# Absolute values on ScalarE, the low parts ahead of the division and one wo addition in the attention of a hybrid block

## The chip, the cores and the metric

The kernel runs on one core of one Trainium2 chip. The metric is device time in microseconds (us) of one execution. The engines are named as in the profile: PE (TensorE, with its weight loads as PEld), DVE (VectorE), ACT (ScalarE), POOL (GpSimd) and SP (SyncE, which issues plain DMAs).

## The reference

Input: 8 x 512 = 4096 rows of 128 numbers. Four parts follow each other, each with a layernorm ahead of it and a residual: a first block `attn_a` (products of cosines, a small feed-forward net), a mixture of eight experts, a linear attention `attn_b`, and the experts again. What is changed lies in the attention:

```python
def _phi(x, rf, m):
    norms_sq = jnp.sum(x * x, axis=-1, keepdims=True)
    proj = jnp.einsum('bhtd,md->bhtm', x, rf)
    scale = jnp.exp(-norms_sq * 0.5) / math.sqrt(m)
    return jnp.concatenate([jnp.cos(proj), jnp.sin(proj)], axis=-1) * scale
...
Q, K, V = (heads(wq), heads(wk), heads(wv))
Qf = _phi(Q, rf, m)
Kf = _phi(K, rf, m)
KV = jnp.einsum('bhnd,bhnv->bhdv', Kf, V)
QKV = jnp.einsum('bhnd,bhdv->bhnv', Qf, KV)
K_sum = jnp.sum(Kf, axis=2)
Z = jnp.maximum(jnp.einsum('bhnd,bhd->bhn', Qf, K_sum)[..., None], 1e-06)
out = (QKV / Z).transpose(0, 2, 1, 3).reshape(B, T, D)
return out @ wo.T
```

There are 16 heads of 8 numbers and 32 random features for each. The sines and cosines are taken of 16 x 32 = 512 projections of each row, for keys and for queries.

## The kernel before, in words

The 4096 rows are eight groups of 512 (four tiles of 128 rows). In the attention each group passes through four stages, and the program is a pipeline over steps n = -1 to 10: step n works on the front part of group n+1 (`head`), the features of group n (`feat`), the tail of group n-1 (`tail`), and the late part of group n-2 (`late`). So n = -1 has a front part alone, n = 0 no tail, n = 1 no late part, n = 2 to 6 have all four, n = 7 has no front part, n = 8 and 9 have tail and late part or the late part alone. Each engine has its own `attention_step`, a list of instructions in program order that is written out by hand; an engine runs its list strictly in order, and the engines meet through semaphores (the dictionary `S`). Nothing else sets the order.

The stages, with the names in the profile. Some tiles share memory with older ones, so that the profile names them by the older name.

- Front part: experts' results are added to the group's rows `x_all` (DVE L1262), statistics (L1214, L1222) and POOL's inverse root give a layernorm that ACT applies (L707, profile name ct). PE transposes it into PSUM bank TB (L1428). ACT copies the transposed rows rounded to the matmul's type into `xt_part[..][0]` (L700, semaphore axt), and DVE writes the low parts, what the rounding left, into `xt_part[..][1]` (L1375, semaphore xt_lo). Products with such rows are three matmuls, high by high, high by low, low by high.
- Angles: four units for each group, each 128 x 1024: units 0 and 1 are the keys' (matmuls L1592), units 2 and 3 the queries' (L1594). PE writes a unit's projections, in turns, to PSUM `F`. DVE rounds them to whole turns (`round_`, L1242) and takes the difference (`less`, L1248) into `ang` (profile name pair). DVE then takes the absolute value of the angles (`absolute`, L826, an AND of the bits) into `ang_abs`. ACT takes the sine of `ang` (L722) and the cosine as a sine of the absolute value (L724). Unit 0 of a group is done at the end of the step of its front part, units 1 to 3 in the next step.
- q, k, v of the front part's rows: four products (L1433 to L1435), each read by ACT (squares L755, values L756). From the squares DVE sums the norms (L1294) and ACT takes the exponential (L731), which needs a table load, as does the next sine after it.
- Features: PE multiplies the key features by the values (L1649), ACT copies the result, kvt (L700, hid<-TA).
- Tail: DVE masks kv (L1288), PE multiplies by the query features (L1619), ACT copies numerator and denominator (L734, L735), DVE works out the scale and multiplies, the division (L1361, `att`, profile name hid). PE transposes att (L1428 into TA), ACT copies it (L700, att_t, profile name w2t), and PE multiplies by wo (L1682 into TB).
- Late part: DVE adds wo's product to the rows, one instruction for each of four tiles (L1278), takes statistics, POOL the root, ACT normalises into row_buf (L707); then the router of the next experts chooses two experts for each row (`choose_next`, twelve small DVE instructions laid between others), and POOL sends the rows out by indirect DMAs (L488).

ACT's list in a full step is: normalise the late rows; exponential; copies of numerator and denominator; copy of the router's transposes; units 1 and 2; normalise the front rows; copy of kvt; copy of the transposed front rows; unit 3; copy of att; the four squares and values; unit 0 of the next group. PE's list around the change: unit 0 (front), transposes of att, four q, k, v products, wo's product.

Of the kernel before, what the change touches and what calls it, by code (L numbers as in the profile page):

```python
# [20 lines left out]
ALU = mybir.AluOpType  # L21
ACT = mybir.ActivationFunctionType
AX = mybir.AxisListType
F32 = mybir.dt.float32
# [4 lines left out]
P = 128  # L29
GT = 4  # L30
# [64 lines left out]
def build(nc, x_in, fw1, fb1, fw2, fb2, gamma1, beta1, gamma2, beta2, wq, wk, wv, wo, rf, wr, ew1, ew2, out):  # L95
# [31 lines left out]
    with ExitStack() as ctx:  # L127
# [45 lines left out]
        x_all = sb("x_all", [P, NT, C])  # L173
# [6 lines left out]
        def halves(n):  # L180
# [24 lines left out]
        xt_part = [[sb(f"xt_part{q}{n}", [P, GN], F32R) for n in range(2)] for q in range(2)]  # L205
# [62 lines left out]
        ang = [pairs[1][q][:, :, :, :].rearrange("p a b c -> p (a b c)") for q in range(2)]  # L268
        ang_abs = [pairs[2][q][:, :, :, :].rearrange("p a b c -> p (a b c)") for q in range(2)]
# [14 lines left out]
        kvt = [hid[0][:, 3, :].rearrange("p (a c) -> p a c", a=4), hid[1][:, 0, :].rearrange("p (a c) -> p a c", a=4)]  # L284
        num_s, den_s, att = [hid[1][:, n, :].rearrange("p (t c) -> p t c", t=GT) for n in (1, 2, 3)]
# [3 lines left out]
        kvm = q_split_mem[:, :, :, :].rearrange("p q t n -> p (q t n)").bitcast(F32).rearrange("p (a j v) -> p a j v", a=4, j=NJ)  # L289
# [55 lines left out]

        S = {name: sem("att_" + name) for name in (
            "var_h", "rstd_h", "var_t", "rstd_t", "ax", "axt_psum", "axt", "xt_lo", "qkv_psum", "qkv_used", "nrm", "scale", "vk", "krep",
            "proj_psum", "ang", "abs", "feat", "kvt_psum", "kvt", "kv_psum", "kvm", "num_psum", "num", "numt_psum", "att",
            "attt_psum", "attt", "wo_psum", "xf", "xft_psum", "xft", "logit_psum", "logit_read", "wo_used",
            "y_used", "picked", "rank_psum", "rank_read", "slots")}  # L350

# [276 lines left out]
        def _(act):  # L628
            a = nc.scalar.activation
# [81 lines left out]
            def attention_step(b, head, feat, tail, late):  # L711
                h, t_, l_ = b.plus(1), b.plus(-1), b.plus(-2)

                def unit(bb, u):

                    kind, half, r = u // 2, u % 2, u % 2
                    if kind == 0:
                        dst = [kfeat[bb.q][:, 2 * half:2 * half + 2, sc, :] for sc in range(2)]
                    else:
                        dst = [qfeat[bb.q][:, sc, 2 * half:2 * half + 2, :] for sc in range(2)]  # L720
                    act.wait_ge(S["ang"], bb.k(u, 4))
                    a(dst[0], ang[r].rearrange("p (a b) -> p a b", a=2), ACT.Sin, scale=TWO_PI)  # L722
                    act.wait_ge(S["abs"], bb.k(u, 4))
                    a(dst[1], ang_abs[r].rearrange("p (a b) -> p a b", a=2), ACT.Sin, bias=half_pi[:, 0:1], scale=-TWO_PI)\  # L724
                        .then_inc(S["feat"], 1)

# [37 lines left out]
        def _(dve):  # L764
# [443 lines left out]
            def attention_step(b, head, feat, tail, late):  # L1208
# [41 lines left out]
                def absolute(bb, u):  # L1250

                    dve.wait_ge(S["ang"], bb.k(u, 4))
                    magnitude(ang_abs[u % 2], ang[u % 2]).then_inc(S["abs"], 1)

                def add_expert(s, tok):

                    x_h = x_all[:, h.tile():h.tile() + GT, :]
                    if s == 0:
                        dve.wait_ge(y_in_loaded[h.q], h.turns(16 * SLOTS))
                    else:  # L1260
                        step.after(tok)
                    ins = v.tensor_tensor(x_h, x_h, y_in[h.q][:, s, :, :], ALU.add)  # L1262
                    if s == 1:
                        ins.then_inc(S["y_used"], 1)
                        dve.wait_ge(S["y_used"], h.n())
                        return None
                    return MARK(ins)
# [5 lines left out]
                r = None  # L1273
                if late:
                    dve.wait_ge(S["wo_psum"], l_.n())
                    for t in range(GT):
                        rows_t = x_all[:, l_.tile() + t, :]
                        ins = v.tensor_tensor(rows_t, rows_t, T_B[:, t * P:(t + 1) * P], ALU.add)  # L1278
                    ins.then_inc(S["wo_used"], 1)
                if late:  # L1280
                    dve.wait_ge(S["wo_used"], l_.n())
                    l_tok = aggregate("t", stats_of("t", l_))
# [54 lines left out]
                if tail:  # L1337
# [16 lines left out]
                    step.after(t_tok)  # L1354
                    t_tok = MARK(v.tensor_tensor(zq[:, 0, :, :], zq[:, 2, :, :], q_scale[t_.q][:, :, :], ALU.mult))
                    r = choose_next(6, r)
                    if feat:
                        absolute(b, 3)
                    r = choose_next(7, r)
                    step.after(t_tok)  # L1360
                    v.tensor_tensor(att.rearrange("p t (h d) -> p t h d", h=H),  # L1361
# [3 lines left out]
                elif feat:  # L1365
                    less(3, tok)
                    v.tensor_scalar(q_scale[b.q][:, :, :], scl[:, :, 0:H], 1.0 / M, None, ALU.mult)
                    absolute(b, 3)
                if late and not tail:
                    for part in range(2, 8):  # L1370
                        r = choose_next(part, r)
                r = choose_next(8, r)
                if head:
                    dve.wait_ge(S["axt"], h.n())
                    v.tensor_tensor(xt_part[h.q][1][:, :], H_B[:, :], xt_part[h.q][0][:, :].bitcast(F32), ALU.subtract)\  # L1375
                        .then_inc(S["xt_lo"], 1)
                    r = choose_next(9, r)
                    tok = round_(h, 0, not feat)
                    r = choose_next(10, r)
                    less(0, tok)  # L1380
                    r = choose_next(11, r)
                    absolute(h, 0)
                elif late:
                    for part in range(9, 12):
                        r = choose_next(part, r)
# [329 lines left out]
```

## Time and profile before

| | |
|---|---|
| median of 3 runs | 754.59 us (751.73 to 756.32) |
| profiled execution | 757.34 us, span of its instructions 755.6 us |
| PE busy | 497.8 us (66% of the span), weight loads 384.2 us |
| DVE busy | 447.4 us (59%) |
| ACT busy | 357.8 us (47%) |
| POOL busy | 392.4 us (52%) |
| mean granted clock of TensorE | 0.844 |

Rows of a timeline give start, duration, engine, line, operation, output and inputs, and in brackets the idle time of that engine just before with what ended it. Rows of the chain of waits give start, duration and what the end of the program hung on. The profile's line numbers are those of the kernel before.

### The profile page before, as it was taken

The page shows a single profiled execution, that of the slowest core. Times are in us where ns is not written, and L with a number is a line of the kernel's source. Part 1 is how long each engine was busy: PE and PEld are TensorE (multiplying, and loading weights), DVE is VectorE, ACT ScalarE, POOL GpSimd, SP SyncE. Part 2 cuts the span into 40 slices and gives each one's busy share as a digit, 9 for nine tenths or more (in the row PEclk, how much of TensorE's full clock was granted, in tenths as well). Part 3 has the DMA queues.
Part 4 walks back from the last instruction along what each step waited for, and adds up shares of the span by engine and source line. Part 5 has one row for each costly group of instructions (what it writes and reads, how often), then busy time and mean ns, then how long its engine had stood idle before and what let it go on. Part 6 is the DMA issues. An engine that isn't in the chain of part 4 may idle for free.

```text
span 755.6 us, 10769 instructions
## 1 busy us (share of the span) xinstructions
PE 497.8 (66%) x3472; PEld 384.2 (51%) x3475; DVE 447.4 (59%) x1608; ACT 357.8 (47%) x579; POOL 392.4 (52%) x491
## 2 busy tenths in 40 slices
PE   0037678281203999995478888889964139999950
PEld 0015345161203999994354565646642129999940
DVE  3775788634601454553489999999963504554525
ACT  3204777353101454551397877877751114645510
POOL 4521424877773677765011225644554735777650
PEclk9999588585555999998699999999976559999985
DMA  7992000111111334342200000100000113343319
GB/s 189 420 429 94 0 1 6 39 43 34 54 54 48 95 103 137 109 123 69 81 29 29 29 29 30 55 16 19 30 30 29 54 49 89 105 140 106 95 43 332
DMA packets 33628, 65.50 MB, mean 87 GB/s; under 512 B 7592, under 2 KB 17072, under 8 KB 31536
## 3 DMA queue, kind: packets, MB, share of 16 engines
q1 hardware_dynamic: 22672, 39.22, 15.2%
q0 software_dynamic: 10912, 25.74, 10.9%
q8 instruction: 21, 0.34, 0.2%
q14 instruction: 23, 0.19, 0.1%
HBM read 28.45 MB, written 36.49 MB: 86 GB/s over the span
## 4 chain that ended last, share of the span: by engine, by line
PE 42%; DVE 22%; POOL 11%; issue 10%; ACT 8%; DMA 4%; SPq 2%; POOLq 0%; DVEq 0%
PE TB L1442 16%; POOL xs_dram L488 8%; PE F L1433 4%; PE F L1435 4%; PE F L1434 4%; PE TA L1428 3%; DVE pair L1248 2%; PE F L1592 2%; ACT pair L641 2%; ACT sm L641 1%; PE TB L1682 1%; DVE x_all L1262 1%; PE TA L1649 1%; DVE ct L988 1%; DMA w_nat<-in_L_attn_a_b 1%
## 5 line engine op out<-in xcount | busy, mean ns | idle before, releaser
L554 POOL DMA_INDIRECT y_dram<-pair,scatter_idx x128 | 128.6, 1005 | 56.4 <-issue 41.7
L1442 PE MATMUL TB<-ew,hid 128*128 128x128 f32 x1024 | 119.6, 275 | 0.0
L1442 PEld LDWEIGHTS TB<-ew,hid 128*128 128x128 f32 x1024 | 116.9, 192 | 0.4 <-ACT hid L690 0.4
L690 ACT ACTIVATE hid<-F 128x1024 f32<-128x1024 f32 x64 | 65.7, 1027 | 88.7 <-PE F L1435 88.7
L821 DVE CAST xt_part<-TA 128x512 fp32r<-128x512 f32 x32 | 22.1, 692 | 124.2 <-PE TA L1428 124.2
L488 POOL DMA_INDIRECT xs_dram<-features,slot_idx x64 | 65.1, 1017 | 24.2 <-issue 19.3
L488 POOL DMA_INDIRECT xs_dram<-row_buf,slot_idx x64 | 63.9, 999 | 20.9 <-issue 20.9
L1428 PE MATMUL TA<-ident,pair 128*128 128x128 f32 x128 | 20.2, 282 | 60.9 <-DMA pair<-xs_dram,gather_all 60.9
L1433 PE MATMUL F<-xt_part,ew_part 128*128 128x512 f32 x128 | 54.8, 428 | 3.0 <-DVE xt_part L822 3.0
L1435 PE MATMUL F<-xt_part,ew_part 128*128 128x512 f32 x128 | 51.9, 406 | 0.0
L1434 PE MATMUL F<-xt_part,ew_part 128*128 128x512 f32 x128 | 51.4, 402 | 0.0
L1428 PEld LDWEIGHTS TA<-ident,pair 128*128 128x128 f32 x128 | 16.5, 145 | 65.2 <-DMA pair<-xs_dram,gather_all 61.1
L1242 DVE TENSOR_SCALAR pair<-F 128x1024 f32<-128x1024 f32 x32 | 38.8, 1214 | 9.2 <-PE F L1592 8.0
L687 ACT ACTIVATE half_tanh<-meta 128x4 f32<-128x4 f32 x32 | 6.7, 209 | 77.9 <-DVE meta L1144 76.8
L1162 DVE TENSOR_TENSOR pair<-TB,weight 128x512 f32<-128x512 f32 x32 | 22.1, 692 | 34.0 <-PE TB L1442 33.8
L549 POOL DMA_INDIRECT pair<-xs_dram,gather_idx x28 | 27.3, 974 | 27.4 <-DVE gather_idx L1146 20.1
L1248 DVE TENSOR_TENSOR pair<-F,pair 128x1024 f32<-128x1024 f32 x32 | 38.8, 1212 | 0.2
L1649 PE MATMUL TA<-features,pair 128*32 128x256 f32 x512 | 31.0, 396 | 11.6 <-issue 7.0
L724 ACT ACTIVATE features<-pair,half_pi 128x1024 f32<-128x1024 f32 x32 | 36.5, 1141 | 0.0
L611 POOL TENSOR_TENSOR pair<-hid,order_key 128x512 f32<-128x512 f32 x8 | 11.7, 1460 | 47.0 <-ACT order_key L731 47.0
L722 ACT ACTIVATE features<-pair 128x1024 f32<-128x1024 f32 x32 | 33.8, 1057 | 4.3 <-DVE pair L1248 4.2
L1592 PE MATMUL F<-ew_part,xt_part 128*128 128x512 f32 x96 | 28.6, 429 | 7.8 <-ACT xt_part L700 5.5
(307 smaller groups left out, 1233.8 us busy)
## 6 DMA issues: line engine op xcount, KB each, us to landing
xs_dram<-features SPq DMA_DIRECT2D x16, 1056.0 KB, 23.6
ew<-in_L_ffn_W SPq DMA_DIRECT2D x32, 256.0 KB, 3.1
y_in<-y_dram SPq DMA_DIRECT2D x16, 256.0 KB, 2.9
features<-y_dram SPq DMA_DIRECT2D x16, 256.0 KB, 5.4
x_all<-in_L_attn_a_x SPq DMA_DIRECT2D x8, 256.0 KB, 6.2
y_dram<-pair,scatter_idx POOLq DMA_INDIRECT x128, 2.2
out_dram<-x_all SPq DMA_DIRECT2D x8, 256.0 KB, 6.2
xs_dram<-features,slot_idx POOLq DMA_INDIRECT x64, 2.3
```

The lines of the kernel that those rows point to most:

```text
L488: g.indirect_dma_start(xs_dram[:, :], bass.IndirectOffsetOnAxis(idx[:, k:k + 1], 0), row, None).then_inc(signal, 16)
L554: g.indirect_dma_start(y_dram[:, :], bass.IndirectOffsetOnAxis(scatter_idx[s][:, t:t + 1], 0), expert_out[s][:, t, :], None).then_inc(scat ...
L690: a(hid[s][:, 2 * half:2 * half + 2, :], F[:, 2 * half:2 * half + 2, :], ACT.Gelu).then_inc(eh_ready, 1)
L1242: return MARK(v.tensor_scalar(dst, src, ROUND, ROUND, ALU.add, ALU.subtract))
L1248: v.tensor_tensor(dst, src, dst, ALU.subtract).then_inc(S["ang"], 1)
L1428: ins = tr(dst[:, t * P:(t + 1) * P], src(t), ident[:, :])
L1433: mm(dst, w[0], x[0], start=True, stop=False)
L1434: mm(dst, w[1], x[0], start=False, stop=False)
L1435: return mm(dst, w[0], x[1], start=False, stop=True)
L1442: ins = mm(dst[:, t * P:(t + 1) * P], hidden(c, t), w(c), start=(t == 0 and c == 0 and not onto), stop=(t == GT - 1 and c == 3))
L1592: ins = mm(F[:, c, :], rows_in[:, chunk], wkf_part[w_part][:, :], **flags)
L1649: ins = mm(H_A[j * VW:(j + 1) * VW, a * 2 * P:(a + 1) * 2 * P].rearrange("p (s c) -> p s c", s=2), vk[b.q][:, a, t, j * VW:(j + 1) * VW], ...
```

## The change

Three edits, all in the attention.

1. The absolute values of units 0 and 3 are taken by ACT (`ACT.Abs`) between its sine and its cosine, which waits for them through a new semaphore; those of units 1 and 2 stay on DVE.
2. In steps with a tail and a front part, DVE writes the low parts ahead of the division of att, two places earlier. There the absolute value of unit 3 is gone too.
3. wo's product is added to the rows by one DVE instruction over four tiles, not by four.

```diff
                     a(dst[0], ang[r].rearrange("p (a b) -> p a b", a=2), ACT.Sin, scale=TWO_PI)
-                    act.wait_ge(S["abs"], bb.k(u, 4))
+                    if u in (1, 2):
+                        act.wait_ge(S["abs"], bb.k(u - 1, 2))
+                    else:
+                        a(ang_abs[r], ang[r], ACT.Abs).then_inc(S["abs_act"], 1)
+                        act.wait_ge(S["abs_act"], bb.k(u // 3, 2))
                     a(dst[1], ang_abs[r].rearrange("p (a b) -> p a b", a=2), ACT.Sin, bias=half_pi[:, 0:1], scale=-TWO_PI)\
...
+                def low_part():
+
+                    dve.wait_ge(S["axt"], h.n())
+                    v.tensor_tensor(xt_part[h.q][1][:, :], H_B[:, :], xt_part[h.q][0][:, :].bitcast(F32), ALU.subtract)\
+                        .then_inc(S["xt_lo"], 1)
...
-                    for t in range(GT):
-                        rows_t = x_all[:, l_.tile() + t, :]
-                        ins = v.tensor_tensor(rows_t, rows_t, T_B[:, t * P:(t + 1) * P], ALU.add)
-                    ins.then_inc(S["wo_used"], 1)
+                    rows_l = x_all[:, l_.tile():l_.tile() + GT, :]
+                    v.tensor_tensor(rows_l, rows_l, T_B[:, :].rearrange("p (t c) -> p t c", t=GT), ALU.add).then_inc(S["wo_used"], 1)
...
                     r = choose_next(6, r)
-                    if feat:
-                        absolute(b, 3)
+                    if head:
+                        low_part()
                     r = choose_next(7, r)
...
                     v.tensor_scalar(q_scale[b.q][:, :, :], scl[:, :, 0:H], 1.0 / M, None, ALU.mult)
-                    absolute(b, 3)
...
                 if head:
-                    dve.wait_ge(S["axt"], h.n())
-                    v.tensor_tensor(xt_part[h.q][1][:, :], H_B[:, :], xt_part[h.q][0][:, :].bitcast(F32), ALU.subtract)\
-                        .then_inc(S["xt_lo"], 1)
+                    if not tail:
+                        low_part()
                     r = choose_next(9, r)
                     tok = round_(h, 0, not feat)
                     r = choose_next(10, r)
                     less(0, tok)
                     r = choose_next(11, r)
-                    absolute(h, 0)
```

On DVE, in step n = 3, from the scale of the division (eq) over the division (hid) and the low parts (xt_part) to the addition of wo's product (x_all); pair_1 and pair_0 are the angles of units 3 and 0. Before:

```order
L1355 TENSOR_TENSOR eq<-eq,masked 128x64
L844 TENSOR_REDUCE top<-rest 128x4
L826 TENSOR_SCALAR pair_1<-pair_1 128x1024
L846 TENSOR_TENSOR is_top<-rest,top 128x32
L1361 TENSOR_TENSOR hid<-TA,eq 128x512
L848 TENSOR_TENSOR key<-is_top,bonus 128x32
L1375 TENSOR_TENSOR xt_part<-TB,xt_part 128x512
L850 TENSOR_REDUCE code<-key 128x4
L1242 TENSOR_SCALAR pair_0<-F 128x1024
```

The same place after the change (line numbers are those of the changed file):

```order
L1363 TENSOR_TENSOR eq<-eq,masked 128x64
L848 TENSOR_REDUCE top<-rest 128x4
L1262 TENSOR_TENSOR xt_part<-TB,xt_part 128x512
L850 TENSOR_TENSOR is_top<-rest,top 128x32
L1369 TENSOR_TENSOR hid<-TA,eq 128x512
L852 TENSOR_TENSOR key<-is_top,bonus 128x32
L854 TENSOR_REDUCE code<-key 128x4
L1246 TENSOR_SCALAR pair_0<-F 128x1024
```

The low parts stand where the absolute value of unit 3 stood, ahead of the division instead of behind it, and the absolute value is gone.

On ACT, in step n = 3, from the copy of the transposed front rows (xt_part) over unit 3 (pair_1) to the copy of att (w2t) and the first square. Before:

```order
L700 ACTIVATE xt_part<-TB 128x512
L722 ACTIVATE features<-pair_1 128x1024
L724 ACTIVATE features<-pair_1,half_pi 128x1024
L700 ACTIVATE w2t<-TA 128x512
L755 ACTIVATE hid<-TA 128x256
```

And after:

```order
L700 ACTIVATE xt_part<-TB 128x512
L722 ACTIVATE features<-pair_1 128x1024
L726 ACTIVATE pair_1<-pair_1 128x1024
L728 ACTIVATE features<-pair_1,half_pi 128x1024
L700 ACTIVATE w2t<-TA 128x512
L759 ACTIVATE hid<-TA 128x256
```

One instruction of 128x1024 has come between sine and cosine, ahead of the copy of att and of the squares. The same stands in unit 0 at the end of the step. The number of table loads on ACT is the same in both programs, 23 in the whole program text.

## Rows read from the trace of the kernel before

**Rows 1.** Windows n = 0, n = 3: busy PE, PEld, DVE, ACT, POOL; clock; DMA

```profile
376.00:396.50 20.50, 16.00 (x117) 11.15 (x116) 16.87 (x28) 19.16 (x29) 3.41 (x4) 0.92 0.09 26
...
443.80:468.60 24.80, 20.90 (x178) 14.11 (x177) 23.23 (x69) 19.47 (x33) 13.23 (x15) 1.00 0.14 44
```

**Rows 2.** The chain of waits at the end of step n = 3

```profile
460.42 0.74 PE F L1592 x2
461.16 0.45 PE TA L1428 x4
461.63 0.60 ACT w2t L700
...
464.08 0.91 PE TB L1682 x8
```

**Rows 3.** Timeline of step n = 3: ACT's late rows, then DVE and ACT around unit 3

```profile
444.64 1.65 ACT L707 ACTIVATE row_buf<-x_all,shift_a,rstd_a 128x128 f32<-128x128 f32 x4 [2.47 <-POOL shift_a L596]
...
457.98 0.60 ACT L700 ACTIVATE xt_part<-TB 128x512 fp32r<-128x512 f32 x1 [0.27 <-PE TB L1428]
...
458.27 0.70 DVE L826 TENSOR_SCALAR pair<-pair 128x1024 int32<-128x1024 int32 x1
458.47 1.05 ACT L722 ACTIVATE features<-pair 128x1024 f32<-128x1024 f32 x1
...
458.99 0.68 DVE L1361 TENSOR_TENSOR hid<-TA,eq 128x512 f32<-128x512 f32 x1
459.42 1.14 ACT L724 ACTIVATE features<-pair,half_pi 128x1024 f32<-128x1024 f32 x1
...
459.69 0.68 DVE L1375 TENSOR_TENSOR xt_part<-TB,xt_part 128x512 fp32r<-128x512 f32 x1
...
461.63 0.60 ACT L700 ACTIVATE w2t<-TA 128x512 f32<-128x512 f32 x1 [1.08 <-PE TA L1428]
...
465.01 0.88 DVE L1278 TENSOR_TENSOR x_all<-x_all,TB 128x128 f32<-128x128 f32 x4 [0.25 <-PE TB L1682]
```

**Rows 4.** Timeline: ACT's waits in n = 0 (sine 2, first square) and n = 1 (num)

```profile
384.92 1.06 ACT L722 ACTIVATE features<-pair 128x1024 f32<-128x1024 f32 x1 [0.34 <-DVE pair L1248]
...
392.19 0.39 ACT L755 ACTIVATE hid<-TA 128x256 f32<-128x256 f32 x1 [0.29 <-PE TA L1435]
...
400.96 0.60 ACT L734 ACTIVATE hid<-TA 128x512 f32<-128x512 f32 x1 [2.65 <-PE TB L1619]
```

**Rows 5.** Timeline: unit 0 on PE (n = 1); ACT's copy of att in n = 1, 6, 7

```profile
410.84 1.68 PE L1592 MATMUL F<-ew_part,xt_part 128*128 128x512 f32 x6 [0.69 <-ACT xt_part L700]
...
412.99 0.60 ACT L700 ACTIVATE w2t<-TA 128x512 f32<-128x512 f32 x1 [0.22 <-PE TA L1428]
...
535.60 0.60 ACT L700 ACTIVATE w2t<-TA 128x512 f32<-128x512 f32 x1 [0.23 <-PE TA L1428]
...
557.66 0.58 ACT L700 ACTIVATE w2t<-TA 128x512 f32<-128x512 f32 x1
```

**Rows 6.** Timeline of DVE: wo's product and statistics (n = 1), a dependent pair (n = 8)

```profile
416.37 0.88 DVE L1278 TENSOR_TENSOR x_all<-x_all,TB 128x128 f32<-128x128 f32 x4 [0.60 <-PE TB L1682]
...
417.41 0.87 DVE L1214 BATCH_NORM_STATS2 stats_a<-x_all 128x6 f32<-128x128 f32 x4 [0.16 <-DVE x_all L1278]
...
572.54 0.19 DVE L844 TENSOR_REDUCE top<-logit 128x4 f32<-128x32 f32 x1
572.77 0.19 DVE L846 TENSOR_TENSOR is_top<-logit,top 128x32 f32<-128x32 f32 x1
```

**Rows 7.** The clock in n = 6: timelines of L1649 and its follower, and windows

```profile
526.81 5.35 PE L1649 MATMUL TA<-features,pair 128*32 128x256 f32 x64 [1.39 <-issue]
...
532.21 0.60 ACT L700 ACTIVATE hid<-TA 128x512 f32<-128x512 f32 x1 [1.08 <-PE TA L1649]
...
551.46 3.66 PE L1649 MATMUL TA<-features,pair 128*32 128x256 f32 x64 [1.47 <-issue]
...
528.00:530.00 2.00, 2.00 (x25) 1.22 (x21) 2.00 (x7) 2.00 (x4) 1.39 (x3) 0.50 0.00 0
```

More of the change, by code:

```diff
@@ L347, in build @@
             "var_h", "rstd_h", "var_t", "rstd_t", "ax", "axt_psum", "axt", "xt_lo", "qkv_psum", "qkv_used", "nrm", "scale", "vk", "krep",
-            "proj_psum", "ang", "abs", "feat", "kvt_psum", "kvt", "kv_psum", "kvm", "num_psum", "num", "numt_psum", "att",
+            "proj_psum", "ang", "abs", "abs_act", "feat", "kvt_psum", "kvt", "kv_psum", "kvm", "num_psum", "num", "numt_psum", "att",
             "attt_psum", "attt", "wo_psum", "xf", "xft_psum", "xft", "logit_psum", "logit_read", "wo_used",
```

## The prediction

> **What bounds the kernel now.** I read the page first. Its slices and its chain of waits split the 755.6 us into a first block, two expert phases whose chain is one PE line after the other, and between them the attention, from about 361 to 600 us; the diff touches the attention alone. I then read the attention step by step. The code runs steps n = -1 to 10 (front part of group n+1, features of group n, tail of n-1, late part of n-2); n = 0 and n = 3 are in [rows 1]. A middle step lasts 24.8 us with DVE busy 23.2, PE 20.9 and ACT 19.5; in n = 0 ACT is busy 19.2 of 20.5. So in the middle DVE is nearly full and at the start ACT is.
>
> Busy time does not say which wait ends last, so next came the chain of waits in n = 3 [rows 2]. A step is a ring. From the addition of wo's product (L1278) DVE is most of the chain: statistics, mask, norms, three angle units, up to the division (L1361) and the low parts of the transposed rows (L1375). Then come the rows shown: the last two matmuls of the next unit 0, which need those low parts; the transposes of att; ACT's copy of them (L700, w2t); ACT's squares and PE's q, k, v in turn; wo's product; the addition again.
>
> The timeline of that stretch [rows 3] shows who waits. DVE's third absolute value (458.27, 0.70) stands ahead of division (458.99) and low parts (459.69), and ACT, done with cosine 3 at 460.56, is idle 1.08 before its copy at 461.63. This is the wait that the change takes away. The same idle is 1.06, 1.08, 1.06 and 1.08 us in n = 2 to 5. But it is a wait of the very engine that is given more to do.
>
> **The change part by part.** PE, POOL and SP keep the same instructions in the same order; only DVE's and ACT's change.
>
> *Absolute values off DVE.* Sixteen (units 0 and 3 of eight groups), some 0.70 each here, go. Unit 3's stood in the ring in n = 2 to 5; unit 0's (the end of a step) is followed by the addition of wo's product, which in n = 3 waits for PE anyhow, so that one is worth nothing.
>
> *Low parts ahead of the division.* In n = 3 the copy that they need (axt) ends at 458.58 [rows 3]; DVE would be free for them at 458.27, where its absolute value started. They would run 458.6 to 459.3, and the division to 460.0. PE's six matmuls of unit 0 then run without a break (1.68 us, as in n = 1 [rows 5]) to 460.3 and the transposes, 0.45, to about 460.8. By itself this would let ACT copy att at 460.8, not 461.63: 0.83 us a step, in four steps. DVE waits there for axt for 0.3 us, with choose parts, division and round of unit 0 behind it, and these are all early enough.
>
> *Absolute values on ACT.* No row shows one on ACT. The nearest is the sine on the same tile with plain scale, 1.05 us (458.47 [rows 3]), followed after 0.95 by the cosine, that is 0.1 before the sine ends, since nothing lies between. The new instruction must end, and its semaphore be seen, before the cosine starts. A dependent instruction on DVE starts 0.04 after the end of the one it needs (572.54 + 0.19 to 572.77) [rows 6]. So sine to absolute value 0.95, absolute value to cosine 1.05 + 0.04: the cosine comes e = 1.09 us later. Bounds: 0.95 (pipelined like the sine, no wait seen) to 1.14 + 0.16 = 1.30 (duration of the cosine, and DVE's longest such wait, before L1214). I take 1.09, by the nearest row.
>
> What e costs is e less the room that ACT had behind that cosine: its recorded idle there plus 0.1, as a queued instruction starts that much before the end of the one ahead.
> - Unit 0 at the end of n = -1: ACT goes on through exponential and sine and cosine 1 without a stop to sine 2, which waits 0.34 for DVE [rows 4]: 1.09 - 0.44 = 0.65.
> - Unit 3 in n = 0: the squares wait 0.29 for PE [rows 4]: 0.70.
> - Unit 0 in n = 0 and later: covered by the idle of 2.65 before the copy of num in n = 1 [rows 4] and of 2.47 before row_buf in n = 3 [rows 3] (2.47 to 2.8 in the six steps n = 2 to 7): nothing. Without that cover it would be 1.09 each.
> - Unit 3 in n = 1: the copy of att waits 0.22 [rows 5]: 0.77.
> - Unit 3 in n = 2 to 5: idle 1.06 to 1.08, so -0.08 each, -0.3 in all: ACT takes up the whole 0.83 that the reordering gives, but for a rest.
> - Unit 3 in n = 6: idle only 0.23 [rows 5], because PE ran slower there (below): 0.76.
> - Unit 3 in n = 7: the copy at 557.66 starts as cosine 3 ends [rows 5], no room: 1.09.
>
> Sum: 0.65 + 0.70 + 0.77 - 0.3 + 0.76 + 1.09 = +3.7 us. With e at 0.95 and 1.30 (nine places): +2.4 and +5.6.
>
> *wo added in one instruction.* Four of 128x128 take 0.88 together and the statistics start 0.16 after [rows 6]. One of 128x512 with a PSUM operand takes 0.68 (division). 0.20 saved, in each of eight late steps (n = 2 to 9); each stands on the chain (DVE waits for PE just before it, and statistics and POOL's root follow), so -1.6. Bounds: 0.1 to 0.3 a step, an estimate for an instruction 0.1 slower or faster than the division.
>
> So +3.7 - 1.6 = +2.1 us. The profiled execution took 757.34 us with its span of 755.6, so it would take 759.4; the median of the runs is 754.59, 2.75 under it, so I forecast 754.6 + 2.1 = 756.7 us. Three runs of before spread from 751.73 to 756.32, so about 1% (7.5 us) is what a measurement tells from no change.
>
> *A rule against this change.* The trace has the absolute value at 0.70 on DVE and a pass of that size on ACT at 1.05 [rows 3]. The Trainium skill (ScalarE: Activation LUTs, Rules for kernel authors) says of simple elementwise work (relu, max, add) to use VectorE, not ScalarE, as it is faster per element there. The rows agree on the durations; the rule would have the change lose wherever ACT's time counts, which at its fullest is the first rival; by the rows the idle decides, step by step, and the sum stays.
>
> **The rivals.**
> 1. *Slower: ACT becomes the bound of every step.* If no idle covered any of the sixteen units, 16 x 1.09 - 1.6 = +15.8, 770 us. For it: ACT nearly full in n = 0 [rows 1]. Against: a middle step would have ACT busy 19.5 + 2.2 = 21.7 of 24.8, and the idle before row_buf stands in every one. It decides only if the chain through ACT grows over these 2.5 us. A stronger form, a table load around each absolute value, needs loads that the order with the change doesn't have (23 on ACT before, 23 after). Chance 0.03, both together.
> 2. *Slower by a little: TensorE's clock falls in more steps.* In n = 6 the 64 matmuls of L1649 took 5.35 us against 3.66 in n = 7 [rows 7]: the granted clock was 0.50 (1.2 GHz) from 528 to 530. ACT's copy of kvt then waited 1.08 for PE; in n = 3 ACT had only a wait of 0.27 at this place, before the copy of axt [rows 3]. The 0.8 between them went into ACT's idle before the copy of att, 0.23 for 1.08; after the change that idle is used up, and the 0.8 lands on the chain. One such step is in my sum (0.76 for -0.08). If PE's new gaps brought it into the four others, 4 x 0.84 = +3.4: 754.6 + 5.5 = 760.1. Against: PE has about the same gaps as before. Chance 0.15.
> 3. *A gain: DVE's relief comes through.* If ACT's addition cost far less than e (under 0.3, so that PE's transposes set the copy), -0.83 x 4 - 1.6 = -4.9: 749.7. Against: the sine of that size takes 1.05, and the cosine 1.14 [rows 3]. Chance 0.05.
> 4. *No change.* With e at 0.95 and no fall of the clock in n = 6: 2.4 - 0.84 - 1.6 = 0, 754.6. Chance 0.15.
>
> **How the numbers follow.** The forecast itself, +0.5 to +4.5, has 0.62. Its costs' bounds (2.4 to 5.6, less 2.4 to 0.8) give 754.6 to 759.4; with 2 us on either side for the spread of runs, and part of rival 2, I give 752.6 to 760.6. Faster by over 1% (under 747) needs more than rival 3: 0.02. Slower by over 1% (over 762.1) is rival 1 and rival 2 at its worst with a high e: 0.05. Within 1%: 0.93.
>
> **What would show it.** In the profile after: ACT's new line at about 1.05 us, sixteen times, with the cosine 1.09 behind its start; in n = 2 to 5 ACT without idle from sine 2 to the copy of att, that copy as late after the start of the copy of axt as before (457.98 to 461.63 in n = 3, 3.65 us), and DVE now idle at the addition of wo's product for 1 us or more instead of 0.25; n = 1 and n = 7 longer by 0.6 to 1 us; the six matmuls of unit 0 in one run; the addition at 0.68. Wrong would be: ACT still idle before that copy, the cosine more than 1.3 behind the absolute value, an added table load, an addition of 0.9 or more, or L1649 over 5 us in several middle steps.

## The result, and the profile after

The changed kernel takes a median of 758.24 us (20 runs, 754.55 to 760.15), beside 755.21 for the kernel before on the same chip (20 runs, 751.73 to 757.99). The ratio is 1.0032, with a 95% interval of 1.0016 to 1.0048, or +2.4 us (1.2 to 3.6) on 755.2. That is within 1%; the forecast was +2.1. (The two medians themselves differ by 3.0.) The profiled execution took 760.15 us, the slowest of the 20, with a span of 758.4; that is 2.8 us more in both than the one of before.

The page of after: busy time of each engine (its part 1), and the chain that ended last by engine (part 4).

```profile
PE 498.3 (66%) x3475; PEld 384.3 (51%) x3475; DVE 436.4 (58%) x1568; ACT 373.0 (49%) x595; POOL 386.1 (51%) x491
...
PE 42%; DVE 17%; ACT 15%; POOL 11%; issue 8%; DMA 4%; SPq 1%; POOLq 0%; DVEq 0%
```

Before, DVE was busy 447.4 us and ACT 357.8, and the chain had 22% on DVE and 8% on ACT. So 11.0 us left DVE, 15.2 came to ACT, and the chain went the same way. The groups of instructions by line show the new one, between 360 and 600 us:

```profile
L726 ACT ACTIVATE pair<-pair 128x1024 f32<-128x1024 f32 x16 | 16.8, 1052 | 0.0
```

Sixteen absolute values of 1.05 us, and none ever waits for data: they run wherever ACT's own sequence puts them. What that does to a middle step is seen in the timeline of after, step n = 3 (the answer to [rows 3], first ACT, then PE, then DVE):

```profile
448.46 1.65 ACT L707 ACTIVATE row_buf<-x_all,shift_a,rstd_a 128x128 f32<-128x128 f32 x4 [1.20 <-POOL shift_a L596]
...
461.80 0.60 ACT L700 ACTIVATE xt_part<-TB 128x512 fp32r<-128x512 f32 x1 [0.27 <-PE TB L1433]
462.29 1.05 ACT L722 ACTIVATE features<-pair 128x1024 f32<-128x1024 f32 x1
463.24 1.05 ACT L726 ACTIVATE pair<-pair 128x1024 f32<-128x1024 f32 x1
464.32 1.15 ACT L728 ACTIVATE features<-pair,half_pi 128x1024 f32<-128x1024 f32 x1
465.38 0.57 ACT L700 ACTIVATE w2t<-TA 128x512 f32<-128x512 f32 x1
...
462.45 1.68 PE L1597 MATMUL F<-ew_part,xt_part 128*128 128x512 f32 x6 [0.69 <-ACT xt_part L700]
...
462.43 0.69 DVE L1262 TENSOR_TENSOR xt_part<-TB,xt_part 128x512 fp32r<-128x512 f32 x1 [0.26 <-ACT xt_part L700]
...
463.13 0.69 DVE L1369 TENSOR_TENSOR hid<-TA,eq 128x512 f32<-128x512 f32 x1
...
468.69 0.69 DVE L1287 TENSOR_TENSOR x_all<-x_all,TB 128x512 f32<-128x512 f32 x1 [1.48 <-PE TB L1687]
469.53 0.87 DVE L1218 BATCH_NORM_STATS2 stats_a<-x_all 128x6 f32<-128x128 f32 x4 [0.16 <-DVE x_all L1287]
```

The absolute value starts 0.95 behind the sine, the cosine 1.08 behind the absolute value. The low parts (462.43) now start as soon as the copy axt has ended, and PE's six matmuls of unit 0 run without a break. But the copy of att, which was idle 1.08 before, now has no idle: it starts 3.58 after the copy axt (3.65 before). The idle went over to DVE, which waits 1.48 at the addition of wo's product (0.25 before). The addition takes 0.69 for 0.88. The idle before row_buf, which covers unit 0's absolute value, fell from 2.47 to 1.20 (448.46).

The chain of waits of after in n = 3 (start, length, engine, tensor and line of each piece) answers to [rows 2], where PE's unit 0 and transposes stood at this place:

```profile
461.80 0.60 ACT xt_part L700
462.40 0.95 ACT features L722
463.35 0.95 ACT pair L726
464.30 0.02 issue
464.32 1.15 ACT features L728
465.48 0.48 ACT w2t L700
```

The windows of after (columns as in [rows 1]) show step n = 3 and two stretches of 2 us in n = 1 and n = 2:

```profile
444.50:468.70 24.20, 20.56 (x178) 14.21 (x178) 21.94 (x63) 21.38 (x36) 12.29 (x14) 1.00 0.13 41
...
408.00:410.00 2.00, 2.00 (x24) 0.96 (x20) 1.97 (x4) 2.00 (x5) 0.81 (x2) 0.50 0.00 0
432.00:434.00 2.00, 2.00 (x24) 0.85 (x23) 1.97 (x7) 1.76 (x2) 1.21 (x2) 0.50 0.01 4
```

In the middle step DVE (21.94) and ACT (21.38) are now level, each with less than 3 us to spare. And TensorE's granted clock is 0.50, the level of 1.2 GHz, in n = 1 and n = 2, where in before it fell in n = 6 [rows 7]. The timeline of after has the 64 feature matmuls (L1654, L1649 before) and their follower in n = 1, n = 2 and n = 3:

```profile
406.84 5.35 PE L1654 MATMUL TA<-features,pair 128*32 128x256 f32 x64 [2.13 <-ACT features L728]
431.81 5.20 PE L1654 MATMUL TA<-features,pair 128*32 128x256 f32 x64 [1.43 <-ACT features L728]
456.70 3.66 PE L1654 MATMUL TA<-features,pair 128*32 128x256 f32 x64 [1.37 <-issue]
...
412.25 0.60 ACT L700 ACTIVATE hid<-TA 128x512 f32<-128x512 f32 x1 [1.58 <-PE TA L1654]
437.10 0.60 ACT L700 ACTIVATE hid<-TA 128x512 f32<-128x512 f32 x1 [1.20 <-PE TA L1654]
460.96 0.57 ACT L700 ACTIVATE hid<-TA 128x512 f32<-128x512 f32 x1
```

To see each step apart I take the start of the copy of att as its mark. These starts in after (timeline, the line of n = 3 stands above):

```profile
416.39 0.58 ACT L700 ACTIVATE w2t<-TA 128x512 f32<-128x512 f32 x1
441.23 0.57 ACT L700 ACTIVATE w2t<-TA 128x512 f32<-128x512 f32 x1
...
538.03 0.57 ACT L700 ACTIVATE w2t<-TA 128x512 f32<-128x512 f32 x1
560.92 0.58 ACT L700 ACTIVATE w2t<-TA 128x512 f32<-128x512 f32 x1
```

The table gives the time from mark to mark, in us, for the two kernels and some of the experiments below. The first column is from the first copy axt (369.10 in before, 368.89 in after) to the mark of n = 1. A star marks a step whose feature matmuls were slowed by the clock, 4.95 us or more for 3.66 (in the first column: in n = 0 or n = 1); such a slow stretch is called a fall below.

| kernel | to n = 1 | n = 2 | n = 3 | n = 4 | n = 5 | n = 6 | n = 7 |
|---|---|---|---|---|---|---|---|
| before | 43.89 | 24.15 | 24.49 | 24.76 | 24.56 | 24.65* | 22.06 |
| after | 47.50* | 24.84* | 24.15 | 24.16 | 24.25 | 24.24 | 22.89 |
| wo_alone | 45.04* | 23.95 | 24.30 | 24.29 | 24.35 | 24.36 | 23.54* |
| abs_alone | 48.69* | 24.05 | 24.33 | 24.34 | 24.45 | 25.35* | 23.07 |
| low_alone | 44.02 | 23.52 | 24.42* | 24.20 | 24.01 | 24.02 | 22.07 |
| abs_and_wo | 47.46* | 24.82* | 24.15 | 24.15 | 24.26 | 24.23 | 22.88 |
| after_fill | 46.03 | 23.83 | 24.17 | 24.14 | 24.23 | 24.24 | 22.84 |
| abs_mid_wo | 44.98* | 23.90 | 24.15 | 24.17 | 24.23 | 24.25 | 21.77 |
| low_and_wo | 43.95 | 24.06* | 23.77 | 23.74 | 23.83 | 23.82 | 23.38* |
| low_and_wo_b | 43.72 | 23.34 | 24.18* | 23.75 | 23.81 | 23.82 | 23.38* |
| low_wo_fill | 44.09 | 23.34 | 23.74 | 23.73 | 23.82 | 23.82 | 21.81 |

Up to the mark of n = 7 the profiled executions differ by +3.61 + 0.69 - 0.34 - 0.60 - 0.31 - 0.41 + 0.83 = +3.5 us: the start and the end lose, the middle gains a little, and n = 1 and n = 2 hold a slow clock besides. Up to the first copy axt all kernels run the same instructions, and yet it starts anywhere from 365.46 (abs_and_wo) to 369.10 us (before) in the thirteen profiled executions. So part of the spread of the runs does not come from the attention at all, and the table is the sharper evidence for a step.

### The profile page after: what moved, and what is told of

It is laid out like the page before. It is cut to its first block, busy times and chain, and to the rows that moved or that the text cites. A ratio compares the mean times of both kernels' runs of the same rounds, so it can differ in the third digit from the quotient of the medians.

```text
span 758.4 us, 10748 instructions
## 1 busy us (share of the span) xinstructions
PE 498.3 (66%) x3475; PEld 384.3 (51%) x3475; DVE 436.4 (58%) x1568; ACT 373.0 (49%) x595; POOL 386.1 (51%) x491
## 4 chain that ended last, share of the span: by engine, by line
PE 42%; DVE 17%; ACT 15%; POOL 11%; issue 8%; DMA 4%; SPq 1%; POOLq 0%; DVEq 0%
PE TB L1447 16%; POOL xs_dram L488 8%; PE F L1438 4%; PE F L1440 4%; PE F L1439 4%; PE TA L1654 2%; ACT features L728 2%; PE TA L1433 2%; ACT features L722 2%; ACT pair L641 2%; ACT sm L641 1%; PE TB L1687 1%; ACT pair L726 1%; DVE ct L992 1%; ACT ct L707 1%
## 5 line engine op out<-in xcount | busy, mean ns | idle before, releaser
L554 POOL DMA_INDIRECT y_dram<-pair,scatter_idx x128 | 124.1, 970 | 60.9 <-issue 38.7
L1654 PE MATMUL TA<-features,pair 128*32 128x256 f32 x512 | 32.5, 411 | 13.2 <-issue 7.0
L594 POOL TENSOR_TENSOR rstd_a<-var_a,neg_half 128x4 f32<-128x4 f32 x8 | 8.3, 1033 | 48.1 <-DVE var_a L1233 48.1
```

The lines of the kernel that those rows point to most:

```text
L554: g.indirect_dma_start(y_dram[:, :], bass.IndirectOffsetOnAxis(scatter_idx[s][:, t:t + 1], 0), expert_out[s][:, t, :], None).then_inc(scat ...
L1654: ins = mm(H_A[j * VW:(j + 1) * VW, a * 2 * P:(a + 1) * 2 * P].rearrange("p (s c) -> p s c", s=2), vk[b.q][:, a, t, j * VW:(j + 1) * VW], ...
```

## The experiments

My theory was that of the prediction: the idle of ACT is what pays for the absolute values, so the middle is neutral, the edges lose, and the single addition gives a little back. The rivals were that the reordering carries a gain of its own which ACT eats, that ACT is the bound in every step, and that the clock makes the difference. The numbers quoted are ratios to the kernel before on the same chip, with their 95% interval.

### The parts alone

**wo_alone**: before, with wo's product added in one instruction.

```diff
-                    for t in range(GT):
-                        rows_t = x_all[:, l_.tile() + t, :]
-                        ins = v.tensor_tensor(rows_t, rows_t, T_B[:, t * P:(t + 1) * P], ALU.add)
-                    ins.then_inc(S["wo_used"], 1)
+                    rows_l = x_all[:, l_.tile():l_.tile() + GT, :]
+                    v.tensor_tensor(rows_l, rows_l, T_B[:, :].rearrange("p (t c) -> p t c", t=GT), ALU.add).then_inc(S["wo_used"], 1)
```

> Only the one addition of wo's product, all else as before. Theory (each part acts on its own place of the chain): the addition takes 0.69 for 0.88 and the statistics start 0.2 earlier in each of eight steps, so -1.6 us, ratio 0.998. Rival (another wait takes the 0.2 up, for example PE's transposes of kv behind the addition): 0, ratio 1.000.

Measured: 0.9963 (0.9943 to 0.9982), 751.88 us, or -2.8 us (-4.3 to -1.4). The addition took 0.69, and steps n = 3, 5 and 6 are 0.19 to 0.29 shorter than in before. The gain is real and the -1.6 of the forecast lies in its interval.

**abs_alone**: units 0 and 3 as in the change, low parts at their old place, four additions.

```diff
+                    if u in (1, 2):
+                        act.wait_ge(S["abs"], bb.k(u - 1, 2))
+                    else:
+                        a(ang_abs[r], ang[r], ACT.Abs).then_inc(S["abs_act"], 1)
+                        act.wait_ge(S["abs_act"], bb.k(u // 3, 2))
...
-                    if feat:
-                        absolute(b, 3)
...
-                    absolute(b, 3)
...
-                    absolute(h, 0)
```

> Only the absolute values of units 0 and 3 on ACT; low parts stay behind the division, wo's product is added in four. Theory (ACT's chain): +0.8 and +0.7 in n = 0, +0.8 in n = 1, +1.1 in n = 7, about -0.1 to -0.15 in each of n = 2 to 6, so +2.5 to +3.7 us with the clock's falls, ratio 1.004; in n = 2 to 5 the unit 0 matmuls run nearly in one piece although the low parts stayed behind the division, as the absolute value is gone from ahead of both, and ACT has no idle before the copy of att. Rival (the low parts' place is what the middle steps need): those matmuls still break and the copy of att waits 0.5 us or more for PE there.

Measured: 1.0044 (1.0029 to 1.0059), 758.76 us, or +3.3 us (2.2 to 4.4). In n = 3 to 5 the steps are 0.11 to 0.42 shorter than in before, with no idle before the copy of att; the loss is at the edges (with a slow clock in n = 0) and, in n = 6, in the slow clock (25.35, where the step before took 24.45).

**low_alone**: the low parts ahead of the division, behind the absolute value of unit 3, which stays on DVE; four additions.

```diff
                     if feat:
                         absolute(b, 3)
+                    if head:
+                        low_part()
...
                 if head:
-                    dve.wait_ge(S["axt"], h.n())
...
+                    if not tail:
+                        low_part()
```

> Only the low parts ahead of the division, behind the absolute value of unit 3, which stays on DVE as do all others; wo's product is added in four. Theory (ACT's idle before the copy of att is real room, and the absolute value on ACT is what fills it): in n = 2 to 5 unit 0's matmuls run in one piece and the copy of att starts 0.6 to 0.8 earlier, n = 0, 1 and 7 stay, so -2.4 to -3.2 us, ratio 0.996. Rival (the reordering alone gains nothing, the division waits as much as the low parts gain): within 0.5 us, ratio 1.000.

Measured: 0.9943 (0.9924 to 0.9962), 750.22 us, or -4.3 us (-5.7 to -2.9), more than expected. By the table the profiled execution is 2.3 us shorter up to the mark of n = 7, with a slow clock in n = 3; it took 753.03 us, the longest of its six runs, so the table shows less than the median. The timeline of low_alone has unit 0 in one run (n = 3) and a smaller idle of ACT (n = 4):

```profile
458.09 0.69 DVE L1258 TENSOR_TENSOR xt_part<-TB,xt_part 128x512 fp32r<-128x512 f32 x1 [0.42 <-ACT xt_part L700]
458.11 1.66 PE L1599 MATMUL F<-ew_part,xt_part 128*128 128x512 f32 x6 [0.69 <-ACT xt_part L700]
...
484.45 0.60 ACT L700 ACTIVATE w2t<-TA 128x512 f32<-128x512 f32 x1 [0.51 <-PE TA L1435]
```

The idle before the copy of att is halved (0.51 for 1.08), and the middle steps are about 0.55 shorter (n = 4: 24.20 for 24.76; n = 5: 24.01 for 24.56). It isn't the 0.83 of the prediction: where the absolute value of unit 3 stands on DVE, the low parts and the division come behind it. Moving two instructions is a gain by itself, while the whole change, of which it is a part, is a loss.

**low_and_wo**: low_alone and the single addition together.

> Low parts ahead of the division and one addition of wo's product; all absolute values on DVE. Theory: the two gains add, -2.8 - 1.6 = -4.4 us (-4.0 to -5.2), ratio 0.994, and this is faster than both kernels. Rival (DVE, with all its absolute values, becomes the bound at the addition of wo's product as PE's product comes earlier): -1.6 to -2.5, with DVE not idle before the addition.

Measured: 0.9940 (0.9919 to 0.9961), 750.49 us. The steps n = 3 to 6 take 23.74 to 23.83. The single addition's own gain over low_alone shows in n = 5 and 6 (0.18 and 0.20), and not in the ratio.

**abs_and_wo**: the change without its reordering.

```diff
-                    if head:
-                        low_part()
...
-                    if not tail:
-                        low_part()
+                    dve.wait_ge(S["axt"], h.n())
+                    v.tensor_tensor(xt_part[h.q][1][:, :], H_B[:, :], xt_part[h.q][0][:, :].bitcast(F32), ALU.subtract)\
+                        .then_inc(S["xt_lo"], 1)
```

> The change without its reordering: absolute values of units 0 and 3 on ACT, one addition of wo's product, low parts behind the division. Theory (with the absolute value gone from DVE the low parts are early enough wherever they stand, and ACT sets the copy of att): the same as the change, +2 to +3 us against before, ratio 1.003, ACT without idle before that copy in n = 2 to 5. Rival (the reordering is worth its part of the 0.83 a step): 1.5 us or more slower than the change.

Measured: 1.0033 (1.0015 to 1.0051), 756.98 us, and in the table step for step the same as the change (n = 3: 24.15 and 24.15). Once the absolute value has left DVE, where the low parts stand no longer matters: ACT reaches the copy of att later than PE's transposes in either order (n = 3: they end 0.46 us ahead of it here, 0.82 in after). The reordering pays only in a kernel that does not have the other part of this change.

### What the absolute values cost, and where

**abs_mid_wo**: abs_and_wo, with only unit 3 of groups 2 to 6 on ACT.

```diff
+        abs_on_act = [x for x in abs_order if x[1] == 3 and 2 <= x[0] <= 6]
...
+                    if (bb.off, u) in abs_on_act:
```

> Unit 3's absolute value on ACT in the middle steps n = 2 to 6 alone; all others (unit 0 everywhere, unit 3 in n = 0, 1 and 7) on DVE; low parts behind the division; wo's product in one addition. Theory (the cost of the change sits at the pipeline's ends, in n = 0, 1 and 7, and in the middle ACT only uses up its idle): -1.6 for the additions and about -0.1 in each middle step, so -1.6 to -2.4 us, ratio 0.9975, 5 us below the kernel abs_and_wo. Rival (the absolute value costs in the middle steps too): no better than +1, ratio 1.001 or more.

Measured: 0.9959 (0.9936 to 0.9982), 751.18 us, where all sixteen on ACT gave 1.0033. The middle steps are those of abs_and_wo (24.15, 24.17, 24.23, 24.25), so the middle costs nothing. Against wo_alone, which differs only in these five absolute values, n = 3 to 6 are even 0.11 to 0.15 shorter. n = 7 is 21.77 and not 22.88. Those 1.11 us are the full price of one absolute value on ACT at a place where nothing covers it.

**abs_twice_u0**: the change, with unit 0's absolute value taken twice (the second result is the same).

```diff
-                        a(ang_abs[r], ang[r], ACT.Abs).then_inc(S["abs_act"], 1)
-                        act.wait_ge(S["abs_act"], bb.k(u // 3, 2))
+                        for k_abs in ((0, 1) if u == 0 else (2,)):
+                            a(ang_abs[r], ang[r], ACT.Abs).then_inc(S["abs_act"], 1)
+                            act.wait_ge(S["abs_act"], bb.k(k_abs, 3))
```

> The change with unit 0's absolute value taken twice on ACT. Theory (only the first of the eight is on the chain, the others fill ACT's idle before num in n = 1, 1.57 left, and before row_buf in n = 2 to 7, 1.2 to 1.3 left): +1.1 us over the change, +4 over before, ratio 1.005. Rival (ACT bounds whole steps): +8.6 over the change, ratio 1.015.

Measured: 1.0066 (1.0043 to 1.0089), 758.23 us. By rows, the steps n = 3 to 5 stay at 24.16 to 24.22: the second one costs nothing there. The timeline of abs_twice_u0 shows what paid for it, the idle before row_buf, now 0.21 (in n = 5, where it was 2.60 in before):

```profile
495.95 1.65 ACT L707 ACTIVATE row_buf<-x_all,shift_a,rstd_a 128x128 f32<-128x128 f32 x4 [0.21 <-POOL shift_a L596]
```

So 2.60 us of idle hold two absolute values and no third. What it adds is at the start: the feature matmuls of n = 0 begin 18.00 us after the first copy axt, and 16.79 in after. How the rest of the +2.6 us by ratio over the change comes about is not settled: the clock fell in n = 0 and n = 6 of this execution, and the intervals of the two ratios overlap.

**abs_twice_u3**: the same for unit 3.

```diff
+                        for k_abs in ((1, 2) if u == 3 else (0,)):
+                            a(ang_abs[r], ang[r], ACT.Abs).then_inc(S["abs_act"], 1)
+                            act.wait_ge(S["abs_act"], bb.k(k_abs, 3))
```

> The change with unit 3's absolute value taken twice on ACT (the second again from the angles). Theory (after the change ACT's unit 3 is on the chain in all of n = 0 to 7): 8 x 1.08 = +8.6 us over the change, +11.5 over before, ratio 1.015. Rival (ACT has room there in n = 2 to 6, the +3 comes from elsewhere): +3 to +4 over the change, ratio 1.008.

Measured: 1.0197 (1.0160 to 1.0233), 769.79 us, or 12.5 us by ratio over the change, where 8 x 1.09 = 8.7 was the price of the instructions alone; the forecast of +8.6 was too low. From the mark of n = 2 to that of n = 3 it takes 25.25 us (444.56 to 469.81), 1.10 more than after: that is the second absolute value at full price, as ACT has no idle left. The rest is in other rows. The timeline of abs_twice_u3 around the ends of n = 2 and n = 3:

```profile
445.63 0.44 PE L1439 MATMUL TA<-wqkv_part,xt_part 128*128 128x384 f32 x1 [1.95 <-ACT hid L761]
...
446.78 1.05 PE L1688 MATMUL TB<-wot,w2t 128*128 128x128 f32 x8
...
470.89 0.44 PE L1439 MATMUL TA<-wqkv_part,xt_part 128*128 128x384 f32 x1 [1.93 <-ACT hid L761]
...
472.64 1.91 PE L1688 MATMUL TB<-wot,w2t 128*128 128x128 f32 x8
...
469.81 0.58 ACT L700 ACTIVATE w2t<-TA 128x512 f32<-128x512 f32 x1
496.52 0.58 ACT L700 ACTIVATE w2t<-TA 128x512 f32<-128x512 f32 x1
```

and its window at the end of n = 3:

```profile
472.00:474.00 2.00, 2.00 (x10) 2.00 (x10) 0.00 (x0) 1.59 (x5) 0.67 (x1) 0.50 0.19 63
```

PE waits 1.93 us for ACT before its third q, k, v, the granted clock is 0.50 behind it, and wo's product takes 1.91. The next step is 26.71 long. A step earlier the wait was as long, 1.95, and yet wo's product took 1.05: the clock did not fall there. Against after_fill the steps n = 2, 3 and 6 are 1.08 to 1.10 longer, n = 4, 5 and 7 2.07 to 2.57. So a wait on ACT costs more than itself where the clock falls behind it, and whether it falls isn't told by the length of that wait.

### The clock

**after_fill**: the change, with one matmul of 128x512 ahead of the 64 feature matmuls, in the time in which PE waits for them; it goes into a PSUM bank whose content has been used, and nobody reads it.

```diff
-                    pe.wait_ge(S["feat"], b.k(1, 4))
                     pe.wait_ge(S["qkv_used"], b.k(3, 4))
+                    mm(H_A[:, :], ident[:, :], wqf[:, :], start=True, stop=True)
+                    pe.wait_ge(S["feat"], b.k(1, 4))
```

> The change with one more matmul of 128x512 on PE in steps n = 0 to 7, into the bank that L1654's matmuls overwrite, in the 1.4 to 2.6 us in which PE waits there for cosine 1; nothing reads its result. Theory (in this execution the clock fell to its half in n = 1 and n = 2 at that place and put 1.58 and 1.20 of waiting onto ACT's chain): the 64 matmuls take 3.66 in every step, no such wait, 1 to 2 us under the change, ratio to before 1.001. Rival (the falls come whatever PE does there, or the added matmul delays the 64): 64 matmuls at 5 us in some steps still, and no gain or a loss of up to 0.9 a step.

Measured: 1.0018 (1.0000 to 1.0035), 755.14 us, with runs from 753.52 to 757.82. The timeline of after_fill has the matmuls at full clock in every step, those of n = 1 and n = 2 among them:

```profile
405.26 3.66 PE L1655 MATMUL TA<-features,pair 128*32 128x256 f32 x64 [1.27 <-ACT features L728]
428.85 3.66 PE L1655 MATMUL TA<-features,pair 128*32 128x256 f32 x64 [0.56 <-ACT features L728]
...
413.43 0.57 ACT L700 ACTIVATE w2t<-TA 128x512 f32<-128x512 f32 x1
437.26 0.57 ACT L700 ACTIVATE w2t<-TA 128x512 f32<-128x512 f32 x1
```

PE's wait ahead of them shrank from 1.4 to 0.5 us in n = 2 and later. This kernel shows the change without a slow clock: step n = 2 takes 23.83, not 24.84, so a fall costs 1.0 us there.

**low_and_wo_b** is low_and_wo once more, and **low_wo_fill** is it with the same extra matmul.

> The same kernel as low_and_wo again, for the same runs of before as its follower here. -4 to -5.5 us, ratio 0.993 to 0.9945.

> low_and_wo with one more matmul of 128x512 on PE before the 64 of the features in n = 0 to 7, which nothing reads. Theory (a fall of the clock at that place costs part of its 1.5 to 1.7 us, as ACT's idle before the copy of att is only 0.5 now): no 64 matmuls over 4 us, and 0.5 to 1.5 us less than low_and_wo, ratio 0.992. Rival (the idle hides it): the same as low_and_wo.

Measured: low_and_wo_b 0.9957 (0.9933 to 0.9981), 750.91 us, and low_wo_fill 0.9919 (0.9889 to 0.9949), 747.85 us, the fastest of all and faster than both kernels of this study. The same instructions had slow matmuls in n = 2 and n = 7 one time, in n = 3 and n = 7 the other. The timeline of low_and_wo, n = 2 and n = 3:

```profile
425.14 5.13 PE L1654 MATMUL TA<-features,pair 128*32 128x256 f32 x64 [1.43 <-ACT features L724]
449.26 3.66 PE L1654 MATMUL TA<-features,pair 128*32 128x256 f32 x64 [1.35 <-issue]
```

and that of low_and_wo_b:

```profile
424.79 3.66 PE L1654 MATMUL TA<-features,pair 128*32 128x256 f32 x64 [1.42 <-ACT features L724]
448.16 5.24 PE L1654 MATMUL TA<-features,pair 128*32 128x256 f32 x64 [1.38 <-issue]
```

The waits ahead of them are the same within 0.03 us, and yet one is slow and the other not. In low_wo_fill none was. The two falls of low_and_wo cost 0.72 (n = 2) and 1.57 us (n = 7) against it, more than the 0.5 to 1.5 expected: the expectation took an idle of 0.5 as given, and in n = 7 ACT has none. The Trainium skill (TensorE: Matmul & The Clock Gate, Part 1) says that the throttled clock is the default and that activity releases it; the two kernels with an added matmul, in which no feature matmul was slow, agree. By time the case for the added matmul is weaker: the medians are lower by 1.8 us (after_fill against abs_and_wo), 2.6 and 3.1 (low_wo_fill against low_and_wo and its repeat), but the intervals of the ratios overlap. The six runs of low_wo_fill lie within 1.8 us, the twelve of low_and_wo_b on the same chip within 5.5. In steps: in each of the eleven profiled executions without the added matmul one or two of the eight steps had slow feature matmuls, 18 of 88 in all, with the absolute values on ACT as without; in the two with it, none of 16. That a fall costs time is shown; that the extra matmul gains it back is likely.

## Why the prediction held, and where it didn't

- **The price of one absolute value, e = 1.09.** Right: 1.08 from its start to the cosine in after, 1.10 for a doubled one, 1.11 at n = 7 when it was put back on DVE. The Trainium skill (ScalarE: Activation LUTs, What ACT_TABLE_LOAD costs) gives 186 ns + 0.833 ns for each element of an ACTIVATE with immediates, an estimate of 1.04 for 1024; the row of 1.05 agrees. No table load was added.
- **Unit 0 covered in the middle.** Right, by the idle before row_buf; abs_twice_u0 shows that there was room for one more.
- **The middle, -0.08 each and -0.2 for the addition.** Right in mechanism: ACT takes up all that DVE gives. With both parts the steps n = 3 and n = 5 gained 0.34 and 0.31, where 0.28 was forecast; n = 4 gained 0.60 since before had an unusually long one there. abs_mid_wo measures the term by itself: 0.11 to 0.15 gained a step over wo_alone in n = 3 to 6, for 0.08. And abs_and_wo shows the cause: without the reordering the steps are the same.
- **The edges, 0.65 + 0.70 + 0.77 and 1.09.** Right where the clock is left out: after_fill takes 46.03 to the mark of n = 1, +2.14 against before, and the sum was 2.12. From mark to mark (first copy axt, copies axt of n = 0 and n = 1, copy of att of n = 1) it is 0.78, 0.58 and 0.78 for 0.65, 0.70 and 0.77, so part of that closeness is errors that cancel. In n = 7 it is +0.78 to +0.83, where 1.09 - 0.20 = 0.89 was forecast.
- **wo's addition, -1.6.** Right in sign; by itself it measured -2.8 (-4.3 to -1.4).
- **The step that failed: n = 6, +0.76.** I took the slow clock of one execution for a property of step n = 6. It is one of the execution: it was in n = 6 of before, in n = 1 and n = 2 of after, and the same instructions had it once in n = 2, once in n = 3. (after and abs_and_wo both had it in n = 1 and n = 2, so the kernel may have a share in where it comes; that stays open.) In after, n = 6 gained 0.41 instead of losing 0.76 - 0.20 = 0.56; n = 1 and n = 2 lost 1.47 (47.50 less 46.03) and 1.01 (24.84 less 23.83) that were not in the sum. So the term was put at a place that it doesn't have, and with one fall for the two that came: in this execution it was short by some 1.5 us (1.47 + 1.01 missed, less the 0.56 + 0.41 by which n = 6 came out better).
- **What rival 2 had right.** Its mechanism, a fall that ACT's idle used to hide and now doesn't, is borne out. In before the slow n = 6 took 24.65, beside 24.56 for n = 5 at full clock: 0.1. With the absolute values on ACT a fall costs 1.01 (after, n = 2) or 0.90 (abs_alone, n = 6); with the reordering alone, which leaves 0.5 of idle, 0.72 or 0.44 (low_and_wo n = 2, low_and_wo_b n = 3, each against low_wo_fill), and 1.57 in n = 7, where ACT has no idle at all (23.38 for 21.81). The price of 0.84 was of the right size. The number of its falls, four more steps, did not come: there were two, one of them in a middle step, and the runs do not show that the change brings more of them.
- **The reading of the reordering.** I credited 0.83 a step to the low parts' place. It needs both the place and the absolute value gone from DVE. In n = 4, PE's transposes of att start 3.01 us after the start of the copy axt in before, 2.41 in low_alone (the place alone), 2.54 in abs_and_wo (the absolute value alone) and 2.15 in after (both, 0.86 earlier). With the absolute value on ACT none of it reaches the time; the place alone gives 0.55, which the change then throws away. This didn't enter the sum, but it hid the better kernel: the order and the single addition, with DVE keeping its absolute values, are 0.9940 and 0.9957, not 1.0032.

The sum of the parts without the clock is thus +2.14 - 2.0 + 0.78 = +0.9 us to the mark of n = 7 (after_fill against before), some +0.5 with the forecast's -0.4 for the two additions behind it (an estimate), and the slow clock adds up to 2.5 in an execution like the profiled one. The measured +2.4 lies between. That the forecast of +2.1 comes so near is in part luck: without the fall that it put into n = 6 it would have been 2.1 - 0.84 = +1.3, that term stood in for falls elsewhere, and its middle was a little too cautious.

## What to carry to other kernels

A lower busy share does not say that an engine has room for more work: here the idle to be filled was the receiving engine's own wait for the engine relieved. Look for the idle just before the step where both chains meet, and see whose it is. When several edits go together, run each alone: here the reordering and the single addition were gains by themselves (0.9943 and 0.9963), and the absolute values on ACT ate both. A slow step in one profile may belong to the execution; compare two profiles of the same kernel before a term of a sum is built on it.

## What was not expected of the hardware

The slow clock came in other steps from kernel to kernel and between two executions of the same instructions, with waits of PE ahead of it that were the same (1.43 and 1.42 us, slow and not); its price in these steps went from 0.1 to 1.57 us by how much idle the engine behind it had. Behind a wait of PE of 1.93 us the eight matmuls of wo's product took 1.91 us, and 1.05 behind one of 1.95 a step earlier; with a second absolute value in it a step became 1.08 to 1.10 us longer without such a fall, 2.07 to 2.57 in its wake. One 128x512 matmul in each of PE's waits ahead of the feature matmuls went with full clock in all of these, in both kernels that had it.
